# One of the four decay products that GpSimd multiplies for each pair of images goes to VectorE

### What does this kernel compute?

```python
x = x + _L0_conv_ref(_gn(x))                 # group norm, then a 32x32 DCT
x = x + _L1_conv_ref(_gn(x), ...)            # group norm, then a Mamba-like block
# in the second block, per image, L = 1024 positions, 4 heads of 16, 32 states:
def step(hstate, inp):
    xt, dtt, Bt, Ct = inp
    dA = jnp.exp(dtt * A)
    hstate = hstate * dA[:, :, None, None] + dtt[:, :, None, None] * xt[..., None] * Bt[:, None, None, :]
    y = jnp.einsum('bhpn,bn->bhp', hstate, Ct)
    return (hstate, y)
_, ys = jax.lax.scan(step, h0, ...)
```

### What was edited?

Unit 3 of each pair is no longer one of GpSimd's, and the counts by which others wait for the products follow. ScalarE then writes unit 3's exponential to its PSUM bank, VectorE multiplies it from there between units 2 and 4, and the `diff` of unit 7, which takes the same bank, waits for that product instead of the exponential. `v > 3` takes only unit 3 out; units 7, 11 and 15 stay with GpSimd.

```diff
 def on_pool(v):
-    return v % 4 == 3
+    return v % 4 == 3 and v > 3
 def products(n, v):
-    return UNITS * 3 // 4 * n + v + 1 - (v + 1) // 4
+    return (UNITS - 3) * n + v + 1 - max((v + 1) // 4 - 1, 0)
 def products_pool(n, v):
-    return UNITS // 4 * n + (v + 1) // 4
+    return 3 * n + max((v + 1) // 4 - 1, 0)
...
@@ gpsimd, step(n, p) @@
                 residual(n + 1, 1 - p)
-                main(n, 3)
                 main(n, 7)
...
@@ gpsimd, last pair @@
             x_dt(PAIRS - 1)
-            main(PAIRS - 1, 3)
             main(PAIRS - 1, 7)
```

### Where does the old version spend its time?

How to read it: one execution, slowest core, us unless ns; L and a number is a source line. 1 busy time by engine, 2 the same in 40 slices (tenths; PEclk the granted TensorE clock), 3 DMA queues, 4 the chain that set the end, 5 groups by cost and what they waited for, 6 DMA issues and landing times.

```text
span 381.2 us, 7211 instructions
## 1 busy us (share of the span) xinstructions
PE 335.1 (88%) x2752; PEld 193.8 (51%) x2752; DVE 279.8 (73%) x547; ACT 235.7 (62%) x393; POOL 117.9 (31%) x124
## 2 busy tenths in 40 slices
PE   3459998999899998999899989999899989989652
PEld 1124664465554755466455654475446554565310
DVE  3645678849787887778796987788786978575652
ACT  1034676675866686775866686586766587675621
POOL 3400257014530346015610355023700364033400
PEclk9859999999999999999999999999999999998966
DMA  8973122410260224212060225113131224020211
GB/s 278 193 180 95 41 58 52 118 33 12 57 168 14 86 57 94 73 39 88 31 167 14 86 57 124 57 28 113 32 82 29 70 58 110 15 84 2 57 56 56
DMA packets 24946, 29.19 MB, mean 77 GB/s; under 512 B 19024, under 2 KB 19024, under 8 KB 24912
## 3 DMA queue, kind: packets, MB, share of 16 engines
q1 hardware_dynamic: 24912, 28.73, 28.9%
HBM read 8.67 MB, written 4.19 MB: 34 GB/s over the span
## 4 chain that ended last, share of the span: by engine, by line
PE 73%; DVE 12%; ACT 9%; issue 2%; POOL 2%; DMA 1%; DVEq 0%; POOLq 0%
PE bb L1007 8%; PE fa L971 8%; PE fa L972 7%; PE ba L1096 6%; PE fa L936 4%; PE fa L930 4%; DVE gmat L601 4%; PE ba L1104 4%; PE fa L961 4%; PE ba L1115 3%; PE bb L1070 3%; DVE stats L408 3%; PE fa L953 2%; PE bb L953 2%; ACT td L816 2%
## 5 line engine op out<-in xcount | busy, mean ns | idle before, releaser
L368 POOL TENSOR_TENSOR gmat<-gmat,cbs 128x512 f32<-128x512 f32 x32 | 40.6, 1270 | 39.2 <-ACT gmat L810 39.2
L601 DVE TENSOR_TENSOR gmat<-bb,cbs 128x512 f32<-128x512 f32 x64 | 42.1, 681 | 9.7 <-ACT bb L810 9.4
L1096 PE MATMUL ba<-gmat,xdt 128*32 128x128 f32 x1024 | 40.2, 280 | 7.1 <-POOL gmat L368 3.7
L328 POOL TENSOR_TENSOR gs<-gs,mhalf 128x1 f32<-128x1 f32 x16 | 8.8, 548 | 105.4 <-DVE gs L419 105.4
L810 ACT ACTIVATE bb<-bb 128x512 f32<-128x512 f32 x64 | 34.9, 574 | 6.2 <-PE bb L1070 6.2
L1096 PEld LDWEIGHTS ba<-gmat,xdt 128*32 128x32 f32 x1024 | 25.0, 110 | 23.9 <-issue 23.9
L971 PE MATMUL fa<-uu,conv_w 128*128 128x512 f32 x64 | 34.1, 614 | 0.0
L1007 PEld LDWEIGHTS bb<-ct,xbc 128*128 128x128 f32 x256 | 30.4, 192 | 5.4 <-issue 5.2
L972 PE MATMUL fa<-uu,conv_w 128*128 128x512 f32 x64 | 32.6, 591 | 0.0
L1007 PE MATMUL bb<-ct,xbc 128*128 128x128 f32 x256 | 31.7, 277 | 0.0
L781 ACT ACTIVATE xbc<-fa,wgt 128x512 f32<-128x512 f32 x32 | 21.8, 682 | 14.7 <-PE fa L972 14.2
(11 more groups left out here) (141 smaller groups left out, 714.7 us busy)
## 6 DMA issues: line engine op xcount, KB each, us to landing
uu<-u SPq DMA_DIRECT2D x32, 256.0 KB, 4.3
x_in<-in_x SPq DMA_DIRECT2D x8, 512.0 KB, 5.4
ystack<-mlp SPq DMA_DIRECT2D x16, 256.0 KB, 3.7
out<-res SPq DMA_DIRECT2D x8, 512.0 KB, 2.8
rrow<-in_rrows SPq DMA_DIRECT2D x4, 512.0 KB, 8.4
ct<-xbc SPq DMA_DIRECT2D x16, 128.0 KB, 2.3
lrow<-in_lrows SPq DMA_DIRECT2D x2, 512.0 KB, 10.1
wgt<-in_weight SPq DMA_DIRECT2D x1, 803.5 KB, 7.0
```

The lines of the kernel that those rows point to most:

```text
L368: nc.gpsimd.tensor_tensor(gmat[v % GMATS][:, :, :], gmat[v % GMATS][:, :, :], cbs[:, b, i, :].unsqueeze(1).to_broadcast([P, HEADS, CHUNK]) ...
L601: nc.vector.tensor_tensor(gmat[v % GMATS][:, :, :], diff_banks[v % 4].rearrange("p (h i) -> p h i", h=HEADS), cbs[:, b, i, :].unsqueeze(1) ...
L1096: last = mm(ba[r:r + 2 * HDIM, s, j * CHUNK:(j + 1) * CHUNK], xdt[:, b, i, pair, odd * 2 * HDIM:(odd + 1) * 2 * HDIM], gmat[(2 * i + b) % ...
```

### How long did it take before?

| | before |
|---|---|
| median of 3 runs | 384.18 us (382.33 to 384.92) |
| the profiled execution | 382.98 us, its span 381.2 us |
| PE busy (TensorE matmul) | 335.1 us, 88% |
| DVE busy (VectorE) | 279.8 us, 73% |
| ACT busy (ScalarE) | 235.7 us, 62% |
| POOL busy (GpSimd) | 117.9 us, 31% |
| granted TensorE clock, mean | 0.96 |
| chain that ended last | PE 73%, DVE 12%, ACT 9%, POOL 2% |

### Did it help?

The edit cost 1.2% of the run time.

The changed kernel took 387.36 us (median of 10 runs, 385.6 to 391.79) and the kernel before 382.97 us (380.16 to 384.92): a ratio of 1.0115, 95% interval 1.0083 to 1.0147, so some 4.4 us slower. The profiled execution of the changed kernel took 388.03 us, its span is 386.2 us.

| | before | after |
|---|---|---|
| span of the profiled execution | 381.2 us | 386.2 us |
| PE busy | 335.1 us | 342.1 us |
| DVE busy | 279.8 us | 285.1 us |
| POOL busy | 117.9 us | 107.9 us |

A forecast was written before the change was run, and what follows sets the result against it. It took VectorE to be in the chain of waits around unit 3: seven pairs add 0.8 to 1.4 us, the last gives 0.3 back, about +0.8 on 384.18, so 385.0 us, range 382.3 to 387.4.

The forecast's parts named there:

- VectorE's delay: Decay products, units 2 to 5: statistics and unit 5 come 0.12, perhaps 0.2 us later; seven pairs give 0.8 to 1.4 us.
- The last pair: No statistics; GpSimd's 1.28 us leaves the chain, product some 0.5 us earlier, but a bank wait is added: 0.3 us back.
- The wait that TensorE loses: Before the product after GpSimd's unit 3: 0.39 us removed per pair, slack behind it, tensor queue not helped.
- The sum: Whole kernel: 0.8 to 1.4 us over seven pairs, 0.3 us back in the last, about +0.8 us.
- The two steps: VectorE's later unit 5 in seven pairs, 0.8 to 1.4 us, and the last pair's 0.3 us back.
- a longer delay on VectorE: Upper room in the range: the delay in each pair grows to the full 0.42 us, 3.4 us.
- Slower by over 1%: Outcome for the whole kernel's time, slower than before by more than 1%: chance 0.10.

The follow-up runs named there:

- the second: The changed kernel run once more without an edit, against the kernel before: 385.9 against 383.18 us, ratio 1.0078 (1.0052 to 1.0104).
- TensorE held: Changed kernel, plus a GpSimd product into scratch that TensorE awaits before the product of units 2 and 3: 384.01 us, ratio 1.0048.

### Why was the prediction right in its range and wrong in its cause?

The main cause of the slowdown is TensorE's clock. With unit 3 on VectorE, TensorE idles for 1.30 us before the decay matmul of unit 9, where it had idled for 0.39 us and then for 0.80 us, and behind it, in three of the six middle pairs, the granted clock fell to 1.2 GHz for 3.4 us. The six middle pairs, from VectorE's scan in the second pair to the one in the eighth, took 253.73 and 254.17 us in two profiles, against 251.01 and 251.00 us before. With three matmuls that nobody reads put into that wait, the clock stayed at 2.4 GHz in these pairs, they took 251.53 us and the kernel 381.7 us instead of 385.9 and 387.4. In the kernel before the same three matmuls changed nothing (383.0 us). So of the 2.7 to 3.2 us that the six pairs lost, 2.2 to 2.6 are the clock, 0.7 to 0.9 for each stretch, and 0.52 VectorE's delay. The rest of the fall to 381.7 us lies ahead of these pairs and behind them, and what brought it was not tried.

The Trainium skill, in "TensorE: Matmul & The Clock Gate" (Part 1: The HAM clock gate), says that the array's clock is gated to one of two rates by how busy the engine has been recently. The traces agree on the two rates: windows of 1 us around such a stretch show a granted clock of 1.00 and those inside it 0.50. They agree on the rest too, as far as the six middle pairs go: the fall came behind 1.30 us of idle time and stayed away where matmuls filled part of it.

Point by point:

- **VectorE's delay.** The prediction: the added product costs 0.60 us, the 0.42 us for which VectorE waited hides most of it, 0.12 to 0.2 us a pair remain. Right, a little high: 0.09 us a pair where the clock was full, 0.6 us in seven pairs.
- **The last pair.** It expected 0.5 us from GpSimd's product leaving the chain, less 0.3 us for the bank that is freed later: 0.2 us gained. Up to the output matmul it measured 0.30 us (2.61 to 2.31 us from unit 2's product on); from the pair's scan to the end of the kernel only 0.03 and 0.04 us are left in two profiles of each kernel, whose stretches at 1.2 GHz differ there.
- **The wait that TensorE loses.** Here the prediction failed. It called TensorE's wait of 0.39 us for GpSimd's unit 3 harmless, with slack behind it, and TensorE not helped since its next wait is for unit 5. That is true of the order of the waits, and left out what became of the time: it was added to the next wait. The sum then priced TensorE's work at an unchanged clock throughout, and no term asked whether the clock would hold.
- **The sum.** The two steps as measured at full clock give 0.6 - 0.3 = +0.3 us; the prediction had +0.8. Measured were +4.4 us in the first comparison and +2.7 in the second. The clock's term of 2.2 to 2.6 us was missing.
- **The range and the chances.** 387.36 us lies just inside the range, which ended at 387.4, and that is luck. The room up there was meant for a longer delay on VectorE, 3.4 us, which didn't come (and which would have given 387.6, past the end of the range). And the kernel before, from whose 384.18 us the prediction counted, took 382.97 us in the comparison: 4.4 us on top of 384.18 would have been 388.6. Slower by over 1% had 0.10, and the first comparison came out at 1.15%.

Two things stay open. The first comparison's 4.4 us is more than the clock's 2.2 to 2.6 and the 0.3 together. A stretch of about 7 us at 1.2 GHz in the first pair, worth 2.2 us, comes and goes in both kernels; whether the change makes it more frequent can't be told from four profiles. TensorE's idle time ahead of it is nearly the same in sum, in waits of 0.24, 0.72 and 0.80 us before and of 0.25, 0.20 and 1.30 us after.

The other is what about the idle time lets the clock fall. It need not come in one piece: with unit 3 left on GpSimd and a product that nobody reads added on VectorE, TensorE waited for 0.88 and 0.40 us, apart, and the clock fell in two of the six pairs, for 6.8 us each. With TensorE held in the changed kernel, so that it waited for 0.21 and 1.01 us, it fell in none. The sums sort the four kernels, 1.30 and 1.28 us where it fell, 1.19 and 1.22 us where it didn't, but they lie close together, with one or two profiles of each. Why only some pairs of the same kernel are hit isn't shown either. And the kernel with TensorE held still took 384.01 us against 382.11.

### What carries over to other kernels?

When a wait on TensorE goes away but a later wait ends when it did, the idle time isn't saved, it gathers at the later wait: add it there, and then ask what the engine's clock does with the sparser stretch. Look at the granted clock by stretch in the profile of the changed kernel before looking for an engine that got slower; the same matmuls taking 1.08 us instead of 0.64 are the sign. Where TensorE has to wait in a sparse part anyway, a few matmuls whose output nobody reads, short enough to end inside the wait, can be cheaper than the fall of the clock, as they were here; try them on the kernel before too, to see what they do by themselves.

### What did the runs show of the hardware that was not expected?

- The clock fell after a single wait of 1.30 us in a stretch where TensorE otherwise had work, after two waits of 0.88 and 0.40 us in another kernel, and only in some pairs with the very same order of work: in both profiles of the changed kernel the same three of six (at about 148, 233 and 318 us in the first profile), for 3.4 us each.
- Two kernels whose six middle pairs are 0.5 us apart at full clock were 2.7 to 4.4 us apart on the chip, and the one that is longer at full clock, with three useless matmuls in each of seven pairs, was the fastest kernel of this study (381.7 us).
- GpSimd's product of 128x512 took 1.75 us instead of 1.27 beside a VectorE product that reads and writes SBUF only. Beside VectorE's product of unit 4, which reads PSUM, it took 1.26 us in the kernel before. The Trainium skill, in "GPSIMD Engine Reference" (1. Specifications), says that GpSimd shares its SBUF interfaces with VectorE, with contention when VectorE's instruction has two SBUF inputs. The trace agrees: the added product has two, the one of unit 4 has one.
